# Three unmasked attention blocks rebuilt with keys on partitions, and local scores with full-height products

## The diff under test

In each unmasked block the scores are computed as before for the row maxima alone. The maxima, divided by -16, are written as fp16 into a spare part of the packed queries, whose partner in the packed keys holds 16; the queries are transposed once more (once for both sixteens of the last block), and a second product with operands swapped gives shifted scores with keys on partitions. ACT writes the exponentials of eight heads twice, in one instruction of 128x1024 each: in fp32 and in fp16. GpSimd subtracts them for the low part. The transposes, copies and DVE subtractions of the exponentials go. The last block takes all four score groups' maxima first. In the local attention, queries lie as 4 parts of 32 rows and keys in matching repeats, so that two products of 128 rows replace six of 32; the loads are twelve for three. The context rows of the last stage are loaded when the buffer comes free in the turn. The fixed lists of all engines are new.

```diff
+SHIFT = 16.0
...
-            khl = [b[:].rearrange("p a n -> p (a n)")[:, 0:640].bitcast(H16).rearrange("p (l a t) -> p l a t", l=2, a=4)
-                   for b in kf] + [sb_m(f"khl{u}", [P, 2, 4, 160], H16)[:] for u in (2, 3)]
+            lane["af"] = lane["af"] + [b[:, 1024:1280] for b in lane["ptf"][2:]]
+            lane["aT"] = lane["aT"] + [b[:, 1280:1536].rearrange("p (k t) -> p k t", k=KT_) for b in lane["ptf"][2:]]
+            k_high = [b[:].rearrange("p a n -> p (a n)")[:, 0:640].bitcast(H16).rearrange("p (k t) -> p k t", k=NKV)
+                       for b in kf] + [sb_m(f"k_high{u}", [P, NKV, WIN + T], H16)[:] for u in (2, 3)]
+            k_low = each(sb_m, "k_low", [P, NKV, WIN + T], H16)
...
-        q_h, q_l = [[b[:, n:n + 1024].bitcast(H16) for b in qhl] for n in (0, 1024)]
+        q_rows = [b.bitcast(H16).rearrange("p (v h i m) -> p v h i m", v=4, h=2, i=NBLK) for b in qhl]
         v_h, v_l = [[b[:, n, :] for b in vhl] for n in range(2)]
         qp, kp = v_h, v_l
+        q_first, q_again = [[b[:, n:n + 512].bitcast(H16) for b in big] for n in (1024, 1536)]
+        cT = [b[:, 0:DM] for b in ptf]
+        lg = [b[:, 1536:1664].rearrange("p (n e) -> p n e", n=2) for b in big]
+        wt = [b[:, 1664:1792] for b in big]
...
             def load_q(u):
                 before(u, "wo0")
-                move(qhl[u].bitcast(H16), q_kept[seq(u)].rearrange("p l a h n -> p (l a h n)"), f"q_in{u}")
-                for lo in range(2):
-                    move(khl[u][:, lo, :, 32:160], k_kept[seq(u), :, lo], f"q_in{u}")
+                q, k = q_kept[seq(u)], k_kept[seq(u)]
+                for lo, a in ((0, 0), (0, 1), (1, 0), (1, 1)):
+                    r = slice(32 * (2 * lo + a), 32 * (2 * lo + a) + 32)
+                    move(q_rows[u][r].rearrange("d v h i m -> d v (h i m)"),
+                         q[:, lo, a].rearrange("(v d) h n -> d v (h n)", v=4), f"q_in{u}")
+                for lo, keys in ((0, k_high[u]), (1, k_low[u])):
+                    for n in range(4):
+                        a = n % 2
+                        move(keys[32 * n:32 * n + 32].rearrange("d (v h) t -> d v (h t)", h=2),
+                             k[:, lo, 2 * a:2 * a + 2].rearrange("(v d) h t -> d v (h t)", v=4), f"q_in{u}")
...
             def load_c(u):
-                before(u, "mixs")
-                move(cT[u][:], c_kept[seq(u), :, 0], f"in{u}")
-                move(vp1[u][:], vp_kept[seq(u)], f"in{u}")
-                if seq(u) == LANES - 1:
-                    clear()
+                sp.wait_ge(sig("pv3b", u), at("pv3b", turn[u], u))
+                move(cT[u], c_kept[seq(u), :, 0], f"c_in{u}")
...
             def scores0(u, pair):
 
                 if pair == 0:
-                    pe.wait_ge(sig(f"q_in{u}"), 48 * (turn[u] + 1))
+                    pe.wait_ge(sig(f"q_in{u}"), 192 * (turn[u] + 1))
                     if turn[u]:
                         pe.wait_ge(sig("added", u), at("added", turn[u] - 1, u))
                 else:
...
                 for b in range(2):
                     for hf in range(2):
                         add(ps_f(u, b, 256, hf * 256), identm[:], mask[:], hf == 0)
-                qv = [b[u].rearrange("p (a h i m) -> p a h i m", a=2, h=2, i=NBLK) for b in (q_h, q_l)]
                 for hf in range(2):
                     for i in range(NBLK):
                         for b in range(2):
                             kvl = 2 * pair + b
-                            r = slice(32 * kvl, 32 * kvl + 32)
                             o = ps_f(u, b, 64, hf * 256 + i * 64)
-                            for ab in range(2):
-                                q1, q2 = [v[r, ab, hf, i, :] for v in qv]
-                                k1, k2 = [khl[u][r, lo, ab * 2 + hf, 32 * i:32 * i + 64] for lo in range(2)]
-                                m = add3(o, q1, q2, k1, k2)
+                            q, keys = q_rows[u][:, kvl, hf, i, :], slice(32 * i, 32 * i + 64)
+                            add(o, q, k_high[u][:, 2 * kvl + hf, keys])
+                            m = add(o, q, k_low[u][:, 2 * kvl + hf, keys])
                 S(u, m, f"s0p{pair}")
 
-            def p_transposes(u, n, h):
-
-                if n == "0":
-                    W(f"n0{h}", u)
-                if h == 0:
-                    W("s0m1" if n == "0" else f"e{n}1", u)
-                else:
-                    W(f"pt{n}l0", u)
+            def p_transposes(u, h):
+
+                W(f"n0{h}", u)
+                W("pt0l0" if h else "s0m1", u)
                 for j in range(8):
                     c = slice((8 * h + j) * P, (8 * h + j + 1) * P)
                     m = pe.transpose(ps_f(u, j // 4, P, (j % 4) * P), big[u][:, c], ident[:])
-                S(u, m, f"pT{n}{h}")
+                S(u, m, f"pT0{h}")
...
-                    pe.wait_ge(sig(f"in{u}"), 128 * (turn[u] + 1))
+                    pe.wait_ge(sig(f"in{u}"), 112 * (turn[u] + 1))
                 else:
-                    W("e10", u)
+                    W("s1m0", u)
                 for j in range(8):
                     h = head_at(8 * half + j, 2)
                     r = slice(64 * (h % 2), 64 * (h % 2) + 64)
                     c = slice((h // 2) * P, (h // 2 + 1) * P)
-                    m = mm(ps_f(u, j // 4, P, (j % 4) * P), pt_h[u][r, c], kp[u][r, c], True, True)
+                    m = mm(ps_f(u, j // 4, P, (j % 4) * P), q_first[u][r, c], kp[u][r, c], True, True)
                 S(u, m, f"s1p{half}")
 
+            def queries_again(u, n):
+                W(f"s{n}m1", u)
+                S(u, pack_transposes(u, 0, qp, 8), f"q{n[0]}rp")
+
+            def shifted1(u, half):
+                W("g10" if half else "qR1", u)
+
+                for j in range(8):
+                    h = head_at(8 * half + j, 2)
+                    r = slice(64 * (h % 2), 64 * (h % 2) + 64)
+                    c = slice((h // 2) * P, (h // 2 + 1) * P)
+                    m = mm(ps_f(u, j // 4, P, (j % 4) * P), kp[u][r, c], q_again[u][r, c], True, True)
+                S(u, m, f"u1p{half}")
+
             def pv(u, n, tiles, vp):
 
                 nkh, dv = vp[u].shape[2:4]
-                W(f"pt{n}l1", u)
+                W(f"y{n}1", u)
...
+            def of_head3(hh):
+                r, h = slice(32 * (hh % 4), 32 * (hh % 4) + 32), hh % NHM
+                return r, slice((hh // 4) * P, (hh // 4 + 1) * P), slice((h // 4) * P, (h // 4 + 1) * P)
+
             def scores3(u, sixteen, half):
 
                 n = "3" + "ab"[sixteen]
-                if half == 0:
-                    W("pv3a_out" if sixteen else "mem_out", u)
-                else:
-                    W(f"e{n}0", u)
+                W(f"s{n}m0" if half else "s3am1" if sixteen else "mem_out", u)
                 for j in range(8):
-                    hh = 16 * sixteen + head_at(8 * half + j, 4)
-                    h = hh % NHM
-                    r = slice(32 * (hh % 4), 32 * (hh % 4) + 32)
-                    m = mm(ps_f(u, j // 4, P, (j % 4) * P), qp[u][r, (hh // 4) * P:(hh // 4 + 1) * P],
-                           kp[u][r, (h // 4) * P:(h // 4 + 1) * P], True, True)
+                    r, q, k = of_head3(16 * sixteen + head_at(8 * half + j, 4))
+                    m = mm(ps_f(u, j // 4, P, (j % 4) * P), q_first[u][r, q], kp[u][r, k], True, True)
                 S(u, m, f"s{n}p{half}")
+
+            def shifted3(u, sixteen, half):
+                n = "3" + "ab"[sixteen]
+                W(f"g{n}0" if half else "pv3a_out" if sixteen else "qR3", u)
+                for j in range(8):
+                    r, q, k = of_head3(16 * sixteen + head_at(8 * half + j, 4))
+                    m = mm(ps_f(u, j // 4, P, (j % 4) * P), kp[u][r, k], q_again[u][r, q], True, True)
+                S(u, m, f"u{n}p{half}")
...
-            def exps(u, n, h, scale):
-                W(f"s{n}m{h}", u)
-                if n == "0":
-                    k = slice(16 * h, 16 * h + 16)
-                    f(st32[u][:, 1, k], st32[u][:, 1, k], ACT.Exp, scale=scale)
-                    c = slice(1024 * h, 1024 * h + 1024)
-                    m = f(big[u][:, c], big[u][:, c], ACT.Exp, scale=scale)
+            def exps0(u, h):
+                W(f"s0m{h}", u)
+                k, c = slice(16 * h, 16 * h + 16), slice(1024 * h, 1024 * h + 1024)
+                f(st32[u][:, 1, k], st32[u][:, 1, k], ACT.Exp, scale=SCALE0)
+                S(u, f(big[u][:, c], big[u][:, c], ACT.Exp, scale=SCALE0), f"e0{h}")
+
+            def exps(u, n, h, whole):
+                scale = float(DHX if n == "1" else DHM) ** -0.5
+                W(f"u{n}p{h}", u)
+                if whole:
+                    if h:
+                        W(f"y{n}0", u)
+                    S(u, f(big[u][:, 0:1024], ps_all[u], ACT.Exp, scale=scale), f"x{n}{h}")
                 else:
-                    for j in range(8):
-                        i = 8 * h + j
```

(142 more changed lines are left out.)

255 lines of the change are left out of this document (120 added, 135 removed), and 20 rows, old and new, of the table DONE.

## The program it belongs to

```python
# layer 0, local attention: 32 query heads, 8 key heads of 64, rotary, window of 32 keys, one sink per head
scores = einsum('bhqd,bhkd->bhqk', q, k) * 64 ** -0.5
probs = softmax(concat([where(mask, -inf, scores), sink_col], -1), -1)[..., :-1]
...
# layer 0, cross attention: 16 heads of 16, 128 queries on 128 context rows, no mask
probs = softmax(einsum('bqhd,bkhd->bhqk', q, k_img) / sqrt(16), -1)
img_x = einsum('bhqk,bkhd->bqhd', probs, v_img)
...
# layer 1, attention: 32 query heads on 8 key heads of 8, no mask
probs = softmax(einsum('bsqhd,bthd->bqhst', qh, kh) / sqrt(8), -1)
a_dot = einsum('bqhst,bthd->bsqhd', probs, vh)
```

## Baseline

| | |
|---|---|
| median of 3 runs | 1621.93 us |
| profiled execution | 1621.83 us, span 1620.0 us |
| TensorE matmul busy | 1231.1 us (76%), mean granted clock 0.818 |
| VectorE (DVE) busy | 1084.6 us (67%) |
| ScalarE (ACT) busy | 697.5 us (43%) |
| GpSimd (POOL) busy | 446.0 us (28%) |
| chain that ended last | PE 40%, DVE 31%, ACT 9%, issue 6%, POOL 5%, DMA 4% |

### One profiled run, no edit

The page is one execution under the profiler, slowest core; times in us unless marked ns, Lnnn a source line. Parts: engine busy times, 40 slices in busy tenths (PEclk is TensorE's granted clock), DMA queues, the critical chain, the costliest instruction groups (busy, mean ns, idle before and its releaser), DMA issues.

```text
span 1620.0 us, 32434 instructions
## 1 busy us (share of the span) xinstructions
PE 1231.1 (76%) x12902; PEld 877.1 (54%) x12902; DVE 1084.6 (67%) x2066; ACT 697.5 (43%) x1604; POOL 446.0 (28%) x511
## 2 busy tenths in 40 slices
PE   3877979338677789887798788898776365389996
PEld 1333433237565577765577656777565254256664
DVE  4687786627468788768877687886876288623332
ACT  3232333202255655655554564554665142134432
POOL 2465657503110013200122100132000026513333
PEclk9989989756887769968699966799766579589998
DMA  8043623499920113210122201110000654223332
GB/s 253 27 166 99 231 104 118 172 309 324 278 73 1 44 31 94 78 34 18 40 88 75 61 14 31 55 38 15 1 8 14 208 189 157 73 49 60 60 61 37
DMA packets 125269, 153.32 MB, mean 95 GB/s; under 512 B 24961, under 2 KB 110017, under 8 KB 121601
## 3 DMA queue, kind: packets, MB, share of 16 engines
q1 hardware_dynamic: 117968, 141.87, 27.9%
q0 software_dynamic: 7152, 9.38, 3.6%
HBM read 78.63 MB, written 72.59 MB: 93 GB/s over the span
## 4 chain that ended last, share of the span: by engine, by line
PE 40%; DVE 31%; ACT 9%; issue 6%; POOL 5%; DMA 4%; SPq 1%; POOLq 0%; DVEq 0%
PE ps L1062 31%; ACT big L1534 5%; DVE ptf L1887 5%; PE ps L1236 4%; DVE st L1925 4%; PE ps L1065 3%; ACT ptf L1540 2%; POOL ptf L1633 1%; DVE vhl L1900 1%; DVE st L1870 1%; POOL ptf L1634 1%; DVE big L1873 1%; POOL qst L1639 1%; SPq L930 1%; DVE vhl L1899 1%
## 5 line engine op out<-in xcount | busy, mean ns | idle before, releaser
L1534 ACT ACTIVATE big<-ps,st 128x128 f32<-128x128 f32 x768 | 207.4, 401 | 74.7 <-DVE st L1927 74.6
L1236 PE MATMUL ps<-ident,big 128*128 128x128 f32 x1024 | 172.8, 327 | 34.5 <-DVE ptf L1887 18.8
L1887 DVE TENSOR_TENSOR ptf<-ps,ptf 128x1024 f16<-128x1024 f32 x128 | 154.4, 1216 | 54.0 <-ACT ptf L1540 53.9
L1540 ACT ACTIVATE ptf<-ps 128x1024 f16<-128x1024 f32 x128 | 130.8, 1034 | 118.7 <-PE ps L1236 118.4
L1236 PEld LDWEIGHTS ps<-ident,big 128*128 128x128 f32 x1024 | 144.5, 170 | 58.9 <-ACT big L1534 21.6
L1668 POOL TENSOR_TENSOR rstd<-mv,eps 128x1 f32<-128x1 f32 x64 | 12.1, 189 | 485.2 <-DVE mv L1858 485.2
L1925 DVE TENSOR_REDUCE st<-ps 128x8 f32<-128x1024 f32 x96 | 116.6, 1214 | 26.0 <-PE ps L1062 25.9
L1062 PE MATMUL ps<-experts,ptf 128*128 x312 | 100.5, 384 | 0.0
L869 POOL DMA_INDIRECT out<-ptf x39 | 60.7, 1557 | 135.1 <-ACT ptf L625 92.8
L1633 POOL TENSOR_TENSOR ptf<-big 128x512 f32<-128x512 f32 x40 | 62.6, 1566 | 127.8 <-DVE big L1734 127.8
L1691 POOL TENSOR_TENSOR big<-big,st 128x1024 f32<-128x1024 f32 x32 | 60.9, 1906 | 119.8 <-DVE st L1882 119.8
(11 more groups left out here) (341 smaller groups left out, 2996.0 us busy)
## 6 DMA issues: line engine op xcount, KB each, us to landing
scratch<-blank SPq DMA_DIRECT2D x10, 1950.0 KB, 18.8
q_kept<-qst SPq DMA_DIRECT2D x32, 512.0 KB, 4.8
xall<-q_kept SPq DMA_DIRECT2D x8, 1024.0 KB, 5.1
vhl<-v_kept SPq DMA_DIRECT2D x64, 128.0 KB, 3.0
vall<-q_kept SPq DMA_DIRECT2D x8, 1024.0 KB, 5.0
big<-in_gu SPq DMA_DIRECT2D x8, 1024.0 KB, 5.6
ptf<-scratch SPq DMA_DIRECT2D x39, 130.0 KB, 2.1
k_kept<-kst SPq DMA_DIRECT2D x8, 512.0 KB, 4.2
```

Of the source, the lines that this page charges most:

```text
L1236: m = pe.transpose(ps_f(u, j // 4, P, (j % 4) * P), big[u][:, c], ident[:])
L1534: m = f(big[u][:, i * P:(i + 1) * P], ps_all[u][:, j * P:(j + 1) * P], ACT.Exp, scale=scale, bias=st32[u][:, 3, i:i + 1])
L1540: S(u, f(pt_h[u][:, 1024 * h:1024 * h + 1024], ps_all[u], ACT.Copy), f"pt{n}h{h}")
L1887: S(u, tt(pt_l[u][:, c], ps_all[u], pt_h[u][:, c], ALU.subtract), f"pt{n}l{h}")
```

## Timing with the edit

Run time went up by 3.2%.

The changed kernel takes 1675.4 us, the median of 4 runs (1674.48 to 1680.3), against 1622.9 us for the kernel before in the same comparison: a ratio of 1.0324, with a 95% interval of 1.0304 to 1.0343. It is slower by 53 us, where 90 us less were forecast. The profiled execution took 1680.3 us, with a span of 1678.5 us; it is the slowest of the four, so its stretches add up to 58.5 us more than before and not to 53.

The account below looks back on a forecast made before the run. Bound: TensorE's and VectorE's load together with a lane's chain. The gain, between the chain's 24 us and VectorE's 115, nearer TensorE's 64, was taken as 90 off 1621.9: 1532 us, range 1475 to 1592.

Parts of the forecast that it names:

- front and rear hardly change: Outside the middle part, the program's front and rear were taken to stay nearly the same; no size was given.
- VectorE would be rid of 115 us: Middle part: 96 low-part passes of 1.2 us each leave VectorE, about 115 us; the maxima stay.
- 64 us less of TensorE: Middle part: TensorE loses 126 us of transposes and 35 of local products, gains 55 of second products and at most 42 of transposes.
- The sum of 2 us less for sixteen heads: A lane's chain in the middle part loses 11.4 us and gains about 9.5; twelve times in a lane, 24 us.
- ScalarE's passes: Middle part: 192 exponential passes and 32 copies of about 1.04 us, 233 us, replace 306 us: 73 us less.
- GpSimd's were estimated at 2.6 us: Middle part: GpSimd gains 96 subtractions of 1,024 columns, 250 us, for which it was said to have room.
- The way to the other side that was named: Subtractions of different lanes queue in GpSimd's fixed order: 62 us cost against 24 gained, about 1660 us; slower had chance 0.05.

## Looking back

### Why the prediction was wrong

It forecast 1532 us, 90 us less, from lighter engines and slightly shorter lane chains in the middle part, and said that the rest of the program hardly changes. The kernel takes 1675.4 us instead of 1622.9. An accumulation ends each sequence's turn in the middle part, sixteen in all. Of the 143 us between forecast and result, 62 were lost ahead of the first accumulation; most of the rest is gain that did not come behind it, where the stretch to the last one fell from 711.6 to 707.2 us only.

**The main cause of the longer time is the start of the middle part, which begins to deliver 62 us later (first accumulation at 623 instead of 561 us).** Two things make it up. The ten stores that clear the scratch, which take 53 us to issue, stand ahead of the fourth lane's load of x in the new list, and GpSimd, whose list takes the four lanes' x in order, waits 61 us for that load: with that one load ahead of the stores the kernel took 1640.0 us, 35 us less. And the new layout of the local attention needs twelve loads of queries and keys for a sequence instead of three, so that the stores begin 11 us later than before and the packed keys land behind more loads: with the local scores of before put back as well, the kernel took 1621.7 us, and the first accumulation stood at 560.7 us. With both undone nothing is left of the loss.

**The step that failed for it: "front and rear hardly change".** The sum was made for the steady part, in durations of instructions. That the clearing hung on another load, and that the lists of all engines were new, was in the diff; and in the chain of the kernel before, the first turns already waited for packed keys behind the same stores (a load of 14 us in its chain, from 419 us). It was not priced.

**The second step that failed: that VectorE would be rid of 115 us.** Between the first and the last accumulation its low-part passes did fall by 99 us, but its other work there grew by 62 in six groups, since some of its instructions in SBUF wait until a GpSimd subtraction in progress ends: the scaling of the maxima took 530 ns instead of 187, a 128x64 instruction 1010 instead of 255. With the fourth lane's x loaded ahead of the stores, and each subtraction cut into quarters, longer in all (2.59 instead of 2.13 us), the kernel went from 1640.0 to 1605.7 us; with zeros written in place of the subtractions it went to 1578.5 us. The prediction priced GpSimd's passes as a length in a lane's chain, and asked only whether GpSimd had room. The trace of the kernel before had the effect in small: beside GpSimd's multiplication from 384.10 to 386.00 us, a 128x16 instruction of VectorE that takes 0.17 us elsewhere took 0.90 and ended at 386.03 us. The Trainium skill has this in the page "SBUF — State Buffer", section "Who interferes with whom": VectorE and GpSimd share a pair of ports, and it is an exclusive lock; a VectorE instruction contends for it with two inputs in SBUF, if the GpSimd instruction reads SBUF, or in one of its 2-port modes, and whoever issues first gets it "for the whole instruction". The trace agrees in the end of the wait: the instructions held up end 0.05 to 0.28 us after the subtraction beside them (754.10 after 754.05 us, 750.85 after 750.57). That the scaling, with one input, ran in such a mode is shown by no run. The same section says that a reduction does not contend on this chip; it took 1197 ns beside 1194 before.

**The third step: that 64 us less of TensorE would count.** TensorE's busy time in the stretch did fall, from 578 to 530 us, at a mean granted clock of 0.73 instead of 0.79, and the stretch became 4 us shorter. TensorE's load did not bound it: with zeros in place of the subtractions and the same products, TensorE was busy 523 us and the stretch took 658 us. The part of the change that only relieves TensorE, the local products of 128 rows with their twelve loads, cost 18 us in all (1640.0 against 1621.7 us).

**A term left out of the lane's chain.** The sum of 2 us less for sixteen heads, 24 us in a lane, counts the second products but not the second transposition of the queries and its copy, which they wait for; both are in its sums for the engines. At its own prices (8 x 0.164 and 1.04 us) they take 2.4 us, eight times in a lane, or 19 of the 24 us; in the trace one such pair took 0.62 and 1.01 us.

**Right:** ScalarE's passes were priced at 1.04 us and took 1.03. GpSimd's were estimated at 2.6 us and took 2.14. **The way to the other side that was named** (GpSimd's passes queue and the time is about 1660 us) had the side right and the mechanism wrong: GpSimd stood idle before 49 of the 78 passes in the stretch, 130 us in all, waiting for the exponentials, and the other engines' waits that the profile puts down to a pass come to under 5 us. Nothing shows that they queued to any cost.

**Open:** zeros in place of the subtractions gave 61.5 us, quarters 34. Whether the other 27 are the passes' length in the lanes' chains or hold-ups that remain was not parted; VectorE was busy 496 us in the stretch with whole subtractions, 458 with quarters and 442 with zeros. What bounds the stretch at 658 us with zeros, with TensorE busy 79% (523 of 658), was not sought. And quarters were not run together with the old local scores.

### What to carry to other kernels

In a program of fixed lists, an edit has to be priced where each list begins as well as in its steady part: read from the issues of the DMA queue what stands behind each large transfer, and which engine's list waits for it in order. Work moved to GpSimd has two prices, its length in the chain and the time for which it holds up VectorE's instructions beside it; the second is found by comparing the mean of VectorE's small groups, and shorter GpSimd instructions can lower it at the cost of a longer pass. An engine with a high busy share isn't a bound by that alone: TensorE lost 48 us of busy time and the stretch 4 us, while with its products unchanged the removal of GpSimd's subtractions shortened the stretch by 52 us.

### What the runs showed of the hardware

That VectorE's wait ends with the GpSimd instruction shows in instructions of 128x8 too: one took 1.26 us and ended at 759.61 us, beside a subtraction from 757.44 to 759.56. Which groups are held up depends on what GpSimd does: beside the subtractions, a scalar-tensor-tensor with tensors in SBUF took 947 ns on the mean and a 128x64 tensor-scalar 1010; beside the writing of zeros, the first took 484 (479 before) and the second still 441 (255 before). Ten DMAs of 1,950 KB keep the sync engine for 53 to 55 us in their issue, at 337 GB/s, so that nothing listed behind them is even issued in that time.
